# The class-token tail of a small vision transformer: atom weights in the pixel buffers, turned through four banks

## What was changed

The buffers of the pixels (`xin`, `xg`, `xT`) move out of the memory that the tail reuses. Five input weights and two output weights of the atoms are loaded into them in the last pass, after the last patch product. The other three output weights go into the same places once all input weights are turned. TensorE turns all 20 jobs of input weights, 6 of output weights, 2 of class rows and 9 of output weights in one row over four banks, VectorE copies the even jobs and ScalarE the odd ones, and the hidden products of all five atoms follow, then the candidates as before, two banks further on.

```diff
+EARLY_OUT = 2
...
+        xin_room = sb("xin_room", [128, PS * SIDE])
+        xg_room = sb("xg_room", [128, GRID * PS * PS])
+        xT = sb("xT", [128, 2 * XROWS * GRID + 4])
+        xin = xin_room[0:XROWS, :].rearrange("p (i w) -> p i w", i=PS)
+        xg = xg_room[0:XROWS, :].rearrange("p (x j) -> p x j", x=GRID)
...
-            xin = sb("xin", [XROWS, PS, SIDE], stack=loop)
-            xg = sb("xg", [XROWS, GRID, PS * PS], stack=loop)
-            xT = sb("xT", [128, 2 * XROWS * GRID + 4], stack=loop)
...
-        atom_in_n = [sb(f"atom_in_n{a}", [128, HC, D]) for a in range(ATOMS)]
-        atom_out_n = [sb(f"atom_out_n{a}", [KC, NK, F]) for a in range(ATOMS)]
+        def room(tile, j, n):
+            return tile[:, j * n:(j + 1) * n]
+
+        atom_in_n = [(room(xin_room, a, HC * D) if a < 3 else room(xT, a - 3, HC * D)).rearrange("p (c d) -> p c d", c=HC)
+                     for a in range(ATOMS)]
+        out_rooms = [(xg_room, 0), (xg_room, 1), (xin_room, 0), (xin_room, 1), (xT, 0)]
+        atom_out_n = [room(tile, j, NK * F)[0:KC].rearrange("p (k f) -> p k f", k=NK) for tile, j in out_rooms]
...
-        atom_inT = [sb(f"atom_inT{a}", [KC, NK, HC, 128]) for a in range(2)]
+        atom_inT = [sb(f"atom_inT{a}", [KC, NK, HC, 128]) for a in range(ATOMS)]
...
+        early_turns = in_turns + [job for jobs in out_turns[:EARLY_OUT] for job in jobs]
+        late_turns = cls_turns + [job for jobs in out_turns[EARLY_OUT:] for job in jobs]
+        atom_turns = early_turns + late_turns
...
             # SyncE
+            def load_atoms():
+                for p in range(2):
+                    sp.wait_ge(tok_done[p], PAIRS)
+                for a in range(ATOMS):
+                    sp.dma_start(atom_in_n[a], atom_in_w[a].rearrange("(p c) d -> p c d", c=HC)).then_inc(ld_atom_in, 16)
+                for a in range(EARLY_OUT):
+                    sp.dma_start(atom_out_n[a], atom_out_w[a].rearrange("(k p) f -> p k f", k=NK)).then_inc(ld_atom_in, 16)
+
+            run_stages(sp, stages, store_w1, load_atoms)
...
-            for a in range(ATOMS):
-                sp.dma_start(atom_in_n[a][:], ...).then_inc(ld_atom[a], 16)
-                sp.dma_start(atom_out_n[a][:], ...).then_inc(ld_atom[a], 16)
             sp.dma_start(gate[:], ...).then_inc(ld_cls, 16)
             sp.dma_start(gbias[:], ...).then_inc(ld_cls, 16)
+            sp.wait_ge(c_turned, len(in_turns))
+            for a in range(EARLY_OUT, ATOMS):
+                sp.dma_start(atom_out_n[a], ...).then_inc(ld_atom_out, 16)
...
             # TensorE
-            pe.wait_ge(ld_rows, 16)
+            pe.wait_ge(ld_atom_in, 16 * (ATOMS + EARLY_OUT))
+            pe.wait_ge(out_ready[0], PAIRS)
+            for n, (ins, _) in enumerate(atom_turns):
+                if n == len(early_turns):
+                    pe.wait_ge(ld_rows, 16)
+                if n == len(early_turns) + len(cls_turns):
+                    pe.wait_ge(ld_atom_out, 16 * (ATOMS - EARLY_OUT))
+                if n >= 4:
+                    pe.wait_ge(c_placed[n % 2], (n - 4) // 2 + 1)
+                turn(ins, all_banks[n % 4], c_turned)
             pe.wait_ge(ld_atom_bias, 32)
-            pe.wait_ge(cls_ready, 1)
-            for ins, dst in cls_turns:
-                if n >= 2:
-                    pe.wait_ge(c_placed, n - 1)
-                turn(ins, all_banks[n % 2], c_turned)
-                n += 1
+            for n in range(2):
+                pe.wait_ge(c_placed[n], (len(atom_turns) - n + 1) // 2)
             for a in range(ATOMS):
-                pe.wait_ge(ld_atom[a], 32)
-                for ins, dst in atom_turns[a]:
-                    pe.wait_ge(c_placed, n - 1)
-                    turn(ins, all_banks[n % 2], c_turned)
-                    n += 1
-                pe.wait_ge(c_placed, n)
                 # the hidden products of the atom, banks 2, 3 -> 4, 5
...
             # VectorE
-                v.tensor_copy(dst, all_banks[n % 2][...]).then_inc(c_placed, 1)
+            for n, (ins, dst) in enumerate(atom_turns):
+                if n % 2 == 0:
+                    dve.wait_ge(c_turned, n + 1)
+                    v.tensor_copy(dst, all_banks[n % 4][...]).then_inc(c_placed[0], 1)
...
             # ScalarE
+            act.wait_ge(cls_ready, 1)
+            for n, (ins, dst) in enumerate(atom_turns):
+                if n % 2:
+                    act.wait_ge(c_turned, n + 1)
+                    s_.activation(dst, all_banks[n % 4][...], ACT.Copy).then_inc(c_placed[1], 1)
             # the gelus of the hidden products follow as before
```

More of the change, by code:

```diff
@@ L266, in vit_kernel @@
         ld_rows, ld_atom_bias = sem("ld_rows"), sem("ld_atom_bias")
-        ld_atom = [sem(f"ld_atom_{a}") for a in range(ATOMS)]
+        ld_atom_in, ld_atom_out = sem("ld_atom_in"), sem("ld_atom_out")
         consts, zeros = sem("consts"), sem("zeros")
@@ L298, in vit_kernel @@
         cls_stored, stored = both("cls_stored"), both("stored")
-        c_turned, c_placed, a_hid, a_gelu = sem("c_turned"), sem("c_placed"), sem("a_hid"), sem("a_gelu")
+        c_turned, c_placed, a_hid, a_gelu = sem("c_turned"), both("c_placed"), sem("a_hid"), sem("a_gelu")
         cand_done, cls_step, cls_pool, cls_exp = (sem("cand_done"), sem("cls_step"), sem("cls_pool"),
@@ L365, in vit_kernel @@
                       clsT[:, k, :, :].rearrange("p n b -> p (n b)")) for k in range(NK)]
-        atom_turns = []
+        in_turns, out_turns = [], []
         for a in range(ATOMS):
@@ L371, in vit_kernel @@
                     jobs.append(([atom_in_n[a][:, c + j, k * KC:(k + 1) * KC] for j in range(3)],
[L372 to L375, removed]
+                                 atom_inT[a][:, k, c:c + 3, :].rearrange("p c f -> p (c f)")))
+            in_turns += jobs
+            out_turns.append([(ins, atom_outT[a][:, c:c + 2, :].rearrange("p a d -> p (a d)"))
+                              for c, ins in zip(range(0, HC, 2), folded(atom_out_n[a], HC))])
+        early_turns = in_turns + [job for jobs in out_turns[:EARLY_OUT] for job in jobs]
+        late_turns = cls_turns + [job for jobs in out_turns[EARLY_OUT:] for job in jobs]
+        atom_turns = early_turns + late_turns
         SUMS_STEP, SHIFT_STEP = 4, 13
@@ L422, in turned_tile, with run_stages @@
             return (xnT if n in (2, 3) else tokT)[p]
-        def run_stages(eng, stages, after_first=None):
+        def run_stages(eng, stages, after_first=None, at_last=None):
             for name, p, it in FIRST:
@@ L440, in run_stages @@
                         stages(name, p, it + shift)
+            if at_last:
+                at_last()
             for name, p, behind, shift in ORDER:
@@ L449, in _ @@
             sp.dma_start(tok_n[:], tok_v).then_inc(ld_tok, 16)
-            sp.dma_start(xin[:], x_rows[0:XROWS]).then_inc(x_loaded, 16)
+            sp.dma_start(xin, x_rows[0:XROWS]).then_inc(x_loaded, 16)
             sp.dma_start(attn_n[:], attn_w[0:2].rearrange("w (k p) o -> p w k o", k=NK)).then_inc(ld_attn, 16)
@@ L482, in stages @@
                     sp.wait_ge(x_regrouped, REGROUPS * (it + 1))
-                    sp.dma_start(xin[:], x_rows[bass.ds((it + 1) * XROWS, XROWS)]).then_inc(x_loaded, 16)
+                    sp.dma_start(xin, x_rows[bass.ds((it + 1) * XROWS, XROWS)]).then_inc(x_loaded, 16)
                 if name == "load":
@@ L551, in store_w1 @@
                         sp.dma_start(b2_parts, b2_split[:].bitcast(F32)).then_inc(b2_stored, 16)
-            run_stages(sp, stages, store_w1)
+            def load_atoms():
[6 more added lines that the diff above has]
+            run_stages(sp, stages, store_w1, load_atoms)
             for p in range(2):
@@ L561, in _ @@
             sp.dma_start(atom_bc[:], atom_in_b.rearrange("a (p c) -> p a c", c=HC)).then_inc(ld_atom_bias, 16)
-            for a in range(ATOMS):
-                sp.dma_start(atom_in_n[a][:], atom_in_w[a].rearrange("(p c) d -> p c d", c=HC)).then_inc(ld_atom[a], 16)
-                sp.dma_start(atom_out_n[a][:], atom_out_w[a].rearrange("(k p) f -> p k f", k=NK)).then_inc(ld_atom[a], 16)
             sp.dma_start(gate[:], gate_pair.rearrange("n r d -> (n r) d").unsqueeze(0)
@@ L568, in _ @@
                          .broadcast_to([IMAGES, 2 * NCLS])).then_inc(ld_cls, 16)
+            sp.wait_ge(c_turned, len(in_turns))
+            for a in range(EARLY_OUT, ATOMS):
+                sp.dma_start(atom_out_n[a], atom_out_w[a].rearrange("(k p) f -> p k f", k=NK)).then_inc(ld_atom_out, 16)
             sp.wait_ge(cls_ready, 2)
@@ L886, in _ @@
             run_stages(pe, stages)
-            n = 0
-            pe.wait_ge(ld_rows, 16)
-            pe.wait_ge(ld_atom_bias, 32)
-            pe.wait_ge(cls_ready, 1)
-            for ins, dst in cls_turns:
-                if n >= 2:
-                    pe.wait_ge(c_placed, n - 1)
-                turn(ins, all_banks[n % 2], c_turned)
-                n += 1
-            for a in range(ATOMS):
```

(31 more changed lines are left out.)

## The program it belongs to

```python
hid_all = gelu(einsum('bnd,ahd->bnah', cls_tokens, atom_in_w) + atom_in_b)      # 5 atoms, 768 x 192
sh_pair = hid_all[:, arange(NCLS)[:, None], src, :]
route_out_w = atom_out_w[dst.reshape(-1)].reshape(NCLS, 2, D, H)                # 5 atoms, 192 x 768
route_candidates = einsum('bnrh,nrdh->bnrd', sh_pair, route_out_w) + atom_out_b[dst][None]
chosen_w = take_along_axis(route_probs, chosen_route[..., None], axis=-1)
chosen_cand = take_along_axis(route_candidates, chosen_route[:, :, None, None], axis=2)[:, :, 0]
cls_out = chosen_cand * chosen_w
return concatenate([cls_out, patch_out], axis=1)
```

## Where the time went without the edit

| | us |
|---|---|
| median of 3 runs | 3008.16 (3006.33 to 3010.86) |
| the profiled execution, own time | 3007.5 |
| its span | 3005.7 |
| last store of the image before the last is issued | 2871.19 |
| last product of the last pass starts | 2901.35 |
| first turn of class rows starts | 2911.06 |
| first candidate product starts | 2969.95 |
| store of the class rows is issued | 3001.84 |

### Profiler output for the unedited kernel

How to read it: one execution, slowest core, us unless ns; L and a number is a source line. 1 busy time by engine, 2 the same in 40 slices (tenths; PEclk the granted TensorE clock), 3 DMA queues, 4 the chain that set the end, 5 groups by cost and what they waited for, 6 DMA issues and landing times.

```text
span 3005.7 us, 64321 instructions
## 1 busy us (share of the span) xinstructions
PE 2790.3 (93%) x23190; PEld 2588.1 (86%) x23190; DVE 1950.7 (65%) x4840; ACT 1390.8 (46%) x2902; POOL 555.8 (18%) x1002
## 2 busy tenths in 40 slices
PE   5699999999999999999999999999999999999868
PEld 4688988988898889888988988898889889888756
DVE  4466666676667666776676666667666766776534
ACT  1245444445554444445454545554544455454421
POOL 1112122112111211212122112121211211121000
PEclk9799999999999999999999999999999999999978
DMA  4322221222222122222221222222123222221230
GB/s 116 113 62 87 92 69 66 88 90 69 80 92 90 60 72 92 82 73 84 90 72 61 92 90 68 80 92 90 60 73 92 75 74 90 91 69 61 73 99 9
DMA packets 101374, 238.85 MB, mean 79 GB/s; under 512 B 24950, under 2 KB 78471, under 8 KB 90316
## 3 DMA queue, kind: packets, MB, share of 16 engines
q1 hardware_dynamic: 101324, 238.18, 26.1%
HBM read 164.70 MB, written 13.82 MB: 59 GB/s over the span
## 4 chain that ended last, share of the span: by engine, by line
PE 70%; DVE 20%; issue 4%; POOL 3%; ACT 1%; DMA 1%; SPq 1%; DVEq 0%; POOLq 0%; ACTq 0%
PE banks L675 41%; PE banks L721 17%; DVE inv L1116 7%; PE banks L833 5%; DVE stats L999 2%; DVE sums L1114 2%; DVE hx L1012 2%; PE banks L701 2%; POOL rstd L611 1%; DVE hx L1089 1%; PE banks L851 1%; PE banks L740 1%; POOL hx L620 1%; DVE xnT L1037 1%; DVE headT L1118 1%
## 5 line engine op out<-in xcount | busy, mean ns | idle before, releaser
L609 POOL TENSOR_TENSOR var_eps<-moments,eps 99x2 f32<-99x2 f32 x256 | 49.8, 195 | 2235.8 <-DVE moments L1004 2235.8
L1105 DVE TENSOR_REDUCE nmax<-banks 99x4 f32<-99x788 f32 x384 | 363.0, 975 | 138.6 <-PE banks L833 138.4
L1288 ACT ACTIVATE probs_rest<-banks 99x396 f32<-99x396 f32 x512 | 228.3, 500 | 158.4 <-PE banks L851 150.4
L851 PE MATMUL banks<-q_stack,shared 128*99 128x198 f32 x1536 | 256.8, 278 | 30.1 <-ACT probs_first L1288 26.8
L675 PE MATMUL banks<-tok_wT,xT 128*99 128x192 f32 x1536 | 273.3, 329 | 1.9 <-ACT xT L1244 1.9
L1116 DVE RECIPROCAL inv<-sums 128x198 f32<-128x198 f32 x192 | 267.2, 1392 | 6.6
L721 PE MATMUL banks<-fc_wT,hidT 128*99 128x192 f32 x1536 | 270.5, 326 | 0.0
L721 PE MATMUL banks<-w_sb,hidT 128*99 128x192 f32 x1536 | 270.3, 326 | 0.0
L851 PEld LDWEIGHTS banks<-q_stack,shared 128*99 128x99 f32 x1536 | 181.5, 165 | 102.2 <-ACT probs_rest L1288 49.0
L675 PEld LDWEIGHTS banks<-tok_wT,xT 128*99 128x99 f32 x1536 | 244.0, 168 | 3.0 <-DVE xT L1022 2.3
L675 PE MATMUL banks<-tokT,fc_wT 128*128 128x198 f32 x1920 | 241.1, 279 | 1.3 <-DVE tokT L1037 1.2
(11 more groups left out here) (192 smaller groups left out, 5330.6 us busy)
## 6 DMA issues: line engine op xcount, KB each, us to landing
shared<-w_split SPq DMA_DIRECT2D x64, 1152.0 KB
xin<-in_x_dram SPq DMA_DIRECT2D x32, 1176.0 KB
w_sb<-in_L_ffn_W_dram SPq DMA_DIRECT2D x64, 576.0 KB, 5.6
q_stack<-hi SPq DMA_DIRECT2D x128, 148.5 KB, 2.5
shared<-hi SPq DMA_DIRECT2D x128, 148.5 KB, 2.5
q_stack<-low SPq DMA_DIRECT2D x64, 148.5 KB, 2.4
shared<-low SPq DMA_DIRECT2D x64, 148.5 KB, 2.5
out_dram<-hx SPq DMA_DIRECT2D x64, 73.5 KB
```

The costliest lines, as they stand in the source:

```text
L851: last = t_.matmul(b[s % 2][0:R, kt * SP_:(kt + 1) * SP_], k_stack[p][:, s, kt * R:(kt + 1) * R], q_stack[p][:, s, :], start=True, stop=True)
L1105: v.tensor_reduce(nmax1[p][:, :, 2 * j:2 * j + 2].rearrange("p t h -> p h t"), src, AX, ALU.max, negate=True).then_inc(nmax1_ready[p], 1)
L1288: s_.activation(ring(p, s).rearrange("p k s -> p (k s)"), b[s % 2][0:R, 0:T * SP_], ACT.Exp).then_inc(p1_ready[p], 1)
```

## Measured

| | before, us | after, us |
|---|---|---|
| median of 6 runs each | 3006.15 (2997.43 to 3010.86) | 2984.69 (2976.97 to 2988.85) |
| the profiled execution, own time | 3007.5 | 2976.97 |
| its span | 3005.7 | 2975.2 |
| VectorE takes the first image's last product | 199.90 | 195.82 |
| VectorE takes the last image's last product | 2901.77 | 2891.07 |

What follows compares the result with a forecast made beforehand. Only the end changes: early turning to 2917.4, late loads and nine jobs to 2927, hidden products 23 us to 2950 instead of 2969.5, candidate products unchanged. That is 19 to 20 us earlier: 2989 us, range 2982 to 2998.

Steps and rivals of the forecast that it cites:

- early loads: Last pass: seven weight loads follow its other transfers, near 2871 us, some 30 us ahead of their use.
- one dense row of turns: Tail: turning becomes one dense block; input jobs, six output jobs and class rows end at 2917.4 us.
- a new wait for the three late loads: After input turning: loads start near 2912.5 us, take an estimated 8 us to land; TensorE resumes near 2921.
- waits for the first copies: Start of the tail: four jobs run before 2905.25 us, then TensorE waits to about 2905.9.
- the 16 input jobs behind the first four: Early turning in the tail: 0.4 us counted for each of the 16 remaining input jobs.
- the output jobs and class rows: Early turning in the tail: 3.8 us for six output jobs and 1.3 for the class rows.
- The nine late jobs: Behind the late loads: TensorE resumes near 2921 us, nine more jobs are turned and copied by 2927.
- the hidden products take 18.3 us at the full rate: Five atoms' hidden products: 3.5 us each for three atoms, about 3.9 each for the other two.
- lose some 4 to the slow rate behind the waits: Hidden products: mostly the full rate, some 4 us lost after the waits; all five slow would need about 30.
- the 0.65 between two gelus: Hidden products of two of the five atoms: six columns at 0.65 us each, about 3.9 us an atom.
- the way to a slower time: The 32 passes: moved pixel buffers disturb them, 0.9 us each, 28 us outweighing the gain; ends at 3016 us.

## Review

### Why the prediction was right

The forecast was 2989 us, 19 to 20 us less than before, by shortening the end alone. Measured were 2984.69 us at the median, 21.5 us less. In the two profiles the end, counted from the moment at which VectorE takes the last image's last product, shrank from 103.9 to 84.1 us, by 19.8. The difference between 21.5 and 19.8 lies within the scatter of the passes that the change doesn't touch. The mechanism was right: early loads, one dense row of turns, a new wait for the three late loads. That the sum came out so close is luck in part, since the errors of its terms cancel, as shown below.

The main cause is the early loading, with the order that it makes possible: with the seven weights requested only after the last rows are stored, and all else as changed, the kernel took 3005.05 us, as long as before. The changes do not add up singly. The dense order alone, with late loads and with one copying engine on two banks, took 3010.67 us, and its end was 4.5 us longer than before. Early loads on top of it take 18.4 us from the end (108.4 to 90.0), and the four banks with two copying engines 5.9 more (90.0 to 84.1). Without the early loads, the two copying engines only win back what the order costs (108.4 to 104.1). The early loads in the old order, atom by atom, were not run, so what they are worth without the dense order is not shown. The old chain has one wait for weights, ahead of the first atom; it ends 13.1 us into the end. In the run with early loads and one copying engine the first turn that waits for a copy came at 4.1, so by these two marks some 9 us could have gone in the old order too, an estimate.

Step by step:

- The prediction had VectorE copy once the last rows are stored, so that TensorE waits for the first copies until about 4.2 us into the end. Held: 4.8 us, the rest being rows that landed later.
- It had turning become one dense block, the early jobs ending 11.5 us after that wait. Held as a sum: 11.1 us, TensorE busy throughout. Its parts cancel: the 16 input jobs behind the first four took 7.1 us and not 6.4, the first of them at a granted clock of 0.57, and the output jobs and class rows 4.0 and not 5.1. With one copying engine on two banks the block was not dense: there turn (0.55 us) and copy (0.56 us) of the input jobs alternate on the chain.
- It had the three late loads add a wait, 8 us of landing, of which 3.6 hold TensorE. Right in kind, too small: the landing was 8 us, but it began when the third load was issued, 1.3 us after the last input job was turned, and TensorE stood for 5.3 us. The nine late jobs behind it took 6.4 us, where 6 were forecast. With these loads left out, and early weights turned again in their place, the end shrank by 6.2 us.
- It had the hidden products take 18.3 us at the full rate and lose some 4 to the slow rate behind the waits. That makes 22.3, and 23 went into its sum. This is the step that failed, in both its terms. Five atoms at the full rate take 19.3 us (measured with the seven early loads requested late, granted clock 1.00 in all of the products), since each of the six blocks of an atom with 192 class columns took 8.72 / 12 = 0.73 us and not the 0.65 between two gelus that was read for it. And only 1 us was lost to the clock, not 4: the products took 20.3. The loss was also put down to the wrong thing, the waits; with the late wait removed, the products took 20.3 again and began at a granted clock of 0.53.
- It named as the way to a slower time that moving the pixel buffers might disturb the 32 passes. No sign of it: the passes took 2695 us in the changed kernel's profile, 2700 to 2705 in four kernels made from it, 2702 before.

The steps' errors, +0.6, -0.4, +1.7, +0.4 for the late turns and -2.7 us, nearly cancel, which is why the sum is closer than its parts.

Where the 19.8 us came from, by the chains: 8.2 from the start (13.1 to 4.8), 9.8 from turning (27.3 to 17.5), 7.1 from the hidden products (27.4 to 20.3), less the 5.3 of the new wait. The gain in turning goes for the most part with the four banks and two copying engines: with one on two banks it still took 25.4 us, a part of it by the clock (0.50 in its late jobs, 0.66 in the changed kernel's). But not all of that arrives at the end, since the late loads then held TensorE for 2.9 us and not 5.3: faster turning reaches the new wait sooner. The hidden products' share is the order's and not the loads': with the order alone they took 20.8 us.

Before, spells of turning and of products of some 5 us alternated, and the granted clock of the products moved between 0.50 and 1.00 from one atom to the next; all five in a row got 0.67 at first and then 1.00. The Trainium skill, in "TensorE: Matmul & The Clock Gate", section "A second HAM failure mode: psum-queue depth-cycling", tells of a kernel whose short idle spells between groups of matmuls on cycling banks make the clock swing between half and full rate. The trace of the kernel before shows both, idle spells and swing: turning the weights of the first, third and fifth atom, TensorE was busy for 5.53 of 6.16, 3.73 of 5.00 and 3.76 of 5.00 us, and the granted clock of the five atoms' products was 0.50, 1.00, 0.60, 0.72 and 0.56. That the idle spells cause the swing is not shown: in the run without late loads, the clock fell to half behind 16 us of turning that had no such spells (busy for 5.96 of its last 6.60 us at 1.00, the rest being the wait for the last copy). What made it fall stays open.

### What to carry to other kernels

Buffers that are dead in the last pass are room for the epilogue's weights, and what they save is the wait that the epilogue would start with; a reordering that wants all inputs at once can cost more than it gives unless they are there. Read the end from a mark behind the unchanged part: two executions of the same passes differed by up to 9 us here, half of the effect. What doesn't fit in early becomes the next wait, so count it from the issue of the last late load.

### What the runs showed of the hardware

The output weights moved more slowly than the input weights, though a load of either is 576 KB. The DMA view of the changed kernel, 2860 to 2876 us, in 40 slices of 0.4 us (busy share in tenths, then GB/s):

```profile
DMA  0001499589999999999999999999999999984100
GB/s 0 0 0 27 111 194 190 190 346 380 346 426 403 369 403 392 403 415 426 426 415 415 403 426 412 392 334 238 238 271 230 277 261 284 284 223 108 46 23 23
```

Five input weights, over 128 partitions, moved at 346 to 426 GB/s from the ninth slice on; the two output weights behind them, over 96 partitions in two pieces each, at 223 to 284, with the DMA engines shown as busy in both. Which difference between them does it wasn't tried. The three late loads are all output weights: 1.77 MB take some 7 us at 250 GB/s and 4.4 at 400, an estimate from these rates, so the slower rate may be a part of why they landed 8 us after the last was issued.

Turning alone brought TensorE's granted clock up: in the changed kernel it rose from half rate to full rate with nothing but turns on the engine (0.57 from 2896 to 2900 us, 1.00 from 2900 to 2907).
